# Zeros for the result pairs a step later, three zero products ahead of the second expert, and the last gates ahead of their positions

**Profiler page.** How to read it: one execution, slowest core, us unless ns; L and a number is a source line. 1 busy time by engine, 2 the same in 40 slices (tenths; PEclk the granted TensorE clock), 3 DMA queues, 4 the chain that set the end, 5 groups by cost and what they waited for, 6 DMA issues and landing times.

```text
span 234.6 us, 5269 instructions
## 1 busy us (share of the span) xinstructions
PE 211.3 (90%) x1800; PEld 146.7 (63%) x1806; DVE 173.4 (74%) x502; ACT 128.2 (55%) x272; POOL 130.1 (55%) x212
## 2 busy tenths in 40 slices
PE   7899988999999999998998989999897999999134
PEld 2455664666656757665655656555366999999022
DVE  5888897889999999998997992465542577775043
ACT  7343677677677776965777778672231244431001
POOL 5768677450837847847546073543562665675400
PEclk9999999999999999999999999999998899999857
DMA  6424173606427228249252041210007210111196
GB/s 219 109 76 145 54 274 102 165 9 187 126 72 228 71 72 225 74 118 276 77 178 87 6 135 42 75 38 23 4 0 205 81 57 34 36 59 47 36 333 201
DMA packets 28603, 25.58 MB, mean 109 GB/s; under 512 B 3443, under 2 KB 23945, under 8 KB 28576
## 3 DMA queue, kind: packets, MB, share of 16 engines
q1 hardware_dynamic: 24384, 18.27, 27.0%
q0 software_dynamic: 2240, 4.97, 6.1%
q10 hardware_dynamic: 1952, 1.99, 2.6%
HBM read 10.56 MB, written 8.64 MB: 82 GB/s over the span
## 4 chain that ended last, share of the span: by engine, by line
PE 64%; DVE 11%; DMA 7%; issue 6%; ACT 5%; POOL 4%; SPq 2%; POOLq 0%; DVEq 0%; ACTq 0%
PE bank L438 12%; PE bank L475 8%; PE bank L702 8%; PE bank L385 7%; DVE negmax L950 6%; PE bank L443 3%; PE bank L688 2%; PE bank L684 2%; POOL rows L1242 2%; PE bank L685 2%; PE bank L399 2%; DMA QK<-mT 2%; DMA P<-pairs 2%; PE bank L401 2%; ACT P L734 2%
## 5 line engine op out<-in xcount | busy, mean ns | idle before, releaser
L734 ACT ACTIVATE P<-bank 128x512 f32<-128x512 f32 x128 | 71.8, 593 | 29.1 <-PE bank L438 27.6
L950 DVE TENSOR_REDUCE negmax<-bank 128x2 f32<-128x512 f32 x128 | 82.3, 683 | 6.8 <-PE bank L443 6.3
L438 PE MATMUL bank<-QK 64*128 64x256 f32 x256 | 53.3, 314 | 3.4 <-ACT P L734 1.3
L443 PE MATMUL bank<-QK 62*128 62x256 f32 x256 | 53.0, 315 | 0.1
L438 PEld LDWEIGHTS bank<-QK 64*128 64x128 f32 x256 | 35.6, 185 | 22.3 <-issue 10.9
L1242 POOL DMA_INDIRECT rows<-pay,dest x32 | 32.1, 1003 | 21.7 <-issue 10.5
L443 PEld LDWEIGHTS bank<-QK 62*128 62x128 f32 x256 | 35.3, 185 | 3.5 <-issue 1.8
L475 PE MATMUL bank<-P,VA 128*32 128x256 f32 x512 | 34.3, 385 | 0.5 <-ACT P L734 0.4
L1352 POOL DMA_INDIRECT pairs<-P,token x24 | 23.5, 978 | 11.8 <-issue 4.9
L385 PE MATMUL bank<-idle 128*128 128x512 bf16 x76 | 23.4, 420 | 1.5 <-DVE one L1024 1.2
L702 PE MATMUL bank<-w2s,P 128*128 128x128 f32 x192 | 23.3, 276 | 0.1
(11 more groups left out here) (155 smaller groups left out, 362.8 us busy)
## 6 DMA issues: line engine op xcount, KB each, us to landing
QK<-parts SPq DMA_DIRECT2D x48, 128.0 KB
w1s<-w SPq DMA_DIRECT2D x8, 256.0 KB, 4.7
w2s<-w SPq DMA_DIRECT2D x8, 256.0 KB, 5.1
pairs<-blank SPq DMA_DIRECT2D x4, 512.0 KB
QK<-rows SPq DMA_DIRECT2D x9, 195.0 KB, 3.9
rows<-blank POOLq DMA_DIRECT2D x2, 780.0 KB, 4.6
xin<-x SPq DMA_DIRECT2D x8, 128.0 KB, 3.8
P<-pairs SPq DMA_DIRECT2D x4, 256.0 KB, 5.1
```

The costliest lines, as they stand in the source:

```text
L438: return mm(score_ps[h % 2][:, T * t:T * t + T], q[head_rows(b), h, 1, 128 * t:128 * t + 128], q[head_rows(b), h, 0, :], start=True, stop= ...
L443: return mm(max_bank(b * HEADS + h)[:, T * t:T * t + T], q[used, h, 0, 128 * t:128 * t + 128], q[used, h, 1, :], start=True, stop=True)
L734: fn(P[:, h % 8], score_ps[h % 2][:], ACT.Exp, scale=float(HD) ** -0.5).then_inc(prob_ok, 1)
L950: V.tensor_reduce(negmax[:, h // HALF, :, h % HALF], max_bank(g)[:].rearrange("p (t k) -> p t k", t=TILES), axis=AX.X, op=ALU.max, negate= ...
```

**Old kernel.**

| what | value |
|---|---|
| time, median of three runs | 236.28 us (235.9 to 236.37) |
| the profiled execution's own time | 236.45 us |
| its span in the profile | 234.6 us |
| TensorE, VectorE, ScalarE, GpSimd busy | 90%, 74%, 55%, 55% of the span |
| granted clock over the span | 0.971 |
| step 3, step 4, step 5, step 6 (from one L525 to the next) | 16.18, 16.82, 15.63, 15.60 us |
| TensorE's wait for the row maxima (QK<-mT) at 109.1 us | 0.8 us, once |
| issue of the four zero transfers | 107.15, 121.35, 136.44, 144.98 us |
| last run of `place` in the chain of waits | 167.63 to 169.17 us |
| its pieces from `slot` on | slot 0.19, chosen 0.12, den 0.26, over 0.17, base 0.06, reciprocal 0.09, dest 0.16, seen 0.08, second gate 0.08 us |
| VectorE idle ahead of it, for the positions | 0.45 us |

**Reference program.**

```python
x = x + attention(layernorm(x))            # 16 heads of 8, rotary embedding, softmax over 256 keys
xf = layernorm(x).reshape(2048, 128)
probs = softmax(xf @ w_router)             # 8 experts
gate, eidx = top_k(probs, 2)               # gate is then divided by the sum of the two
pos = cumsum(one_hot(eidx)) - 1            # running number of each token within its expert
keep = pos < 384                           # capacity of an expert
expert_in[e, pos] += xf                    # gathered rows
h = relu(expert_in @ w1 + b1)              # 128 -> 512
expert_out = h @ w2 + b2                   # 512 -> 128
x = x + sum(expert_out[eidx, pos] * gate)  # two results per token
```

**Patch.** The four transfers of zeros into `pairs` are issued in steps 5 to 8 instead of 4 to 7 (step 8 has nothing else on that queue, so its transfer follows that of step 7 at once). Three products of zeros are put in front of the transposes of the second expert. In the last batch's `place` the gates are worked out ahead of the wait for the positions, the count of chosen experts is dropped, and `slot_ok` is raised by the destinations.

```diff
-                if 4 <= s <= 7:
+                if 5 <= s <= 8:
                     n = PER_PART // 4
                     sp.wait_ge(blank_set, 1)
                     sp.dma_start(
-                        pairs[0:PAIRS, :].rearrange("(p r) d -> p r d", r=PER_PART)[:, n * (s - 4):n * (s - 4) + n],
+                        pairs[0:PAIRS, :].rearrange("(p r) d -> p r d", r=PER_PART)[:, n * (s - 5):n * (s - 5) + n],
                         blank[:, 0:1, 0:D].to_broadcast([128, n, D])).then_inc(pairs_set, 16)
...
                 if e == 0:
+                    spin(bank[0], 3)
                     gather(1)
...
             def place(b):
                 p = b % 2
-                dve.wait_ge(pos_ok, b + 1)
                 dve.wait_ge(e2_ok, b + 1)
                 dve.wait_ge(pay_ok, b + 1)
+                if b == BATCHES - 1:
+                    link(V.tensor_scalar(den[:], e2[:], 1.0, None, ALU.add))
+                    link(V.reciprocal(pay[:, p, 0, :, D:D + 1], den[:].unsqueeze(2)))
+                    V.tensor_tensor(pay[:, p, 1, :, D], pay[:, p, 0, :, D], e2[:], ALU.mult)
+                dve.wait_ge(pos_ok, b + 1)
                 for t in range(TILES):
                     i = V.tensor_tensor(
                         hit[:, t], onehot[:, t],
...
                 dve.wait_ge(hit_ok, b + 1)
+                if b == BATCHES - 1:
+                    link(V.tensor_reduce(slot[:], hit[:], axis=AX.X, op=ALU.add))
+                    V.tensor_scalar(over[:], slot[:], float(CAPACITY), float(NOWHERE), ALU.is_ge, ALU.mult)
+                    link(V.scalar_tensor_tensor(out=base[:], in0=besti[:, :, 0:TOPK], scalar=float(CAPACITY), in1=slot[:],
+                                                op0=ALU.mult, op1=ALU.add))
+                    V.tensor_tensor(dest[:, p], base[:], over[:], ALU.add).then_inc(slot_ok, 1)
+                    return
```

**Outcome.** Run time went down by 0.63%.

The changed kernel takes 234.46 us (median of 22 runs, 233.2 to 235.77); beside it the kernel before took 236.12 us (median of 22 runs, 234.14 to 237.47). The ratio is 0.9937 with a 95% interval of 0.9914 to 0.996: faster by 0.63%, or 236.12 x 0.0063 = 1.49 us (0.94 to 2.03 us). The profiled execution of the changed kernel took 234.74 us, with a span of 232.9 us, and its mean granted clock was 0.973.

What follows compares the result with a forecast made beforehand. The prediction took TensorE's waits for data ahead of the second expert, and the low clock behind them, as lying on the chain. Sum: 236.28 - 1.85 - 0.5 = about 233.9 us; predicted 234.0 us, range 233.3 to 235.9.

Steps and rivals of the forecast that it cites:

- The low clock costs 1.85 us: Expert 1's first twelve products, 179.82 to 183.92 us: 4.1 us against about 2.25; three products of zeros keep clock up, minus 1.85 us.
- the 2.25 us that the prediction reckoned with: Time the twelve 128x384 products behind the two gaps need at the upper clock level, wait for the low half counted.
- The gates give 0.5 us: Last run of place: gates moved into VectorE's idle 0.45 us, perhaps exceeding it by 0.1 us; last rows about 0.5 us earlier.
- both chains shift together: The last rows and the places of expert 0 both come about 0.5 us earlier.
- The zeros bring 0.1 us at best: Step 4, where TensorE waited 0.8 us for row maxima: zeros leave it, but hardly held them; minus 0.1 us at best.
- Nothing takes the gain back: Behind the experts: scatters of the results, about 1.3 us each, catch up before the last expert, so no gain is lost.
- The other side: 0.88 us of idling still drops the clock, later, also over expert 1's second layer; moved gates delay hit: 236.8 us; slower 0.06.

**Why the prediction was right, and which step was not.**

The gain has two causes of about the same size. The moved gates bring the second expert (expert 1) 0.45 us earlier, 12.7 instead of 13.2 us behind the last router, in every trace. The three products of zeros are put against a fall of TensorE's clock: in some executions of the kernel before it falls to its lower level behind the two waits ahead of expert 1 (0.95 us for its rows from memory, 0.58 us for the copy of their transposes), and the first layer of that expert takes 4.10 instead of 2.60 us. Executions with a mean granted clock of 0.971 or less were 14 of 36 for the kernel before and 2 of 22 for the changed one, which makes this part about 0.45 us in the mean, an estimate; over all runs they were 19 of 50 without the products and 7 of 54 with them. The gates' part and the price of a fall are shown; how often the products prevent one is argued from the counts.

- **Faster, at 234.0 us, between 233.3 and 235.9 us.** The kernel took 234.46 us, a gain of 1.49 us (0.94 to 2.03 us) where 2.3 us were forecast. The direction was right and so were the gates; the size of the clock's part was not. That the time came out within half a microsecond of the forecast is in part luck: the two causes together account for about 0.9 us of the gain.
- **The low clock costs 1.85 us, all of it on the chain, and the products win all of it back.** This is the step that failed, by its size. The fall is real, and its cost is on the chain: from the first layer of expert 1 to the last scatter of expert 7 it is 39.74 us with it and 38.19 to 38.24 us in the seven traces without. But that is 1.5 us (a first layer of 4.10 against 2.60 us, not against the 2.25 us that the prediction reckoned with), and above all it is not paid in each execution. That the clock stayed at 1.00 in the changed kernel's trace, where it had been 0.57, may therefore be chance as well as the products: without them it stayed there in three of four traces. The kernel before, traced twice more, kept its clock at 1.00 with the same waits of about 1.0 and 0.58 us, took 2.60 us for that layer, and finished in 234.98 and 234.99 us. Of 36 of its executions 14 had the mean clock of the first trace. A price of 1.5 us, or 1.6 us by the difference between the two groups' times (236.68 against 235.07 us), at 14 in 36 against 2 in 22 after the change, comes to (0.39 - 0.09) x 1.5 to 1.6 = 0.45 to 0.48 us, an estimate that takes a low mean clock for a fall at expert 1. The kernel before with the products alone took 0.35 us less (1.1 less to 0.4 more), which agrees with that, and with no gain at all.
- **The gates give 0.5 us, and both chains shift together.** Right. The destinations were ready 0.74 us sooner in the changed kernel's trace, 0.26 us of which came from an earlier start of the whole stage. From the last router to the transposes of expert 1 three traces with the moved gates took 12.66 to 12.76 us and five with the old ones 13.10 to 13.19 us; to the first product of expert 0 it was 6.06 or 6.07 against 6.54 to 6.56 us. The gates exceeded the wait for the positions by a little, as forecast: `hit` began 0.11 us after the end of the positions' last product (167.46 against 167.18 + 0.17 us), where it had begun after 0.03 us. In time alone the step was not resolved: with the old gates put back into the changed kernel the ratio to the kernel before was 0.9989 (0.9949 to 1.003). At one mean clock it can be seen: of the executions with 0.977 or 0.978, the changed kernel's 14 take 234.51 us in the mean and 16 of the kernel before 235.07 us, 0.56 us apart, though the two groups come from different comparisons.
- **The zeros bring 0.1 us at best.** No trace speaks against it: the row maxima that TensorE waits for at about 109 us landed 4.70 us after their issue with the zeros moved (one trace), and 4.62, 4.70, 4.73 and 5.00 us with the zeros still behind them. In time the step is not resolved: with the zeros put back in the changed kernel the ratio to the kernel before was 0.9968 (0.9928 to 1.0008).
- **Nothing takes the gain back.** Right for the scatters: the last scatter of expert 7's results started 2.12 us sooner (217.44 against 219.56 us). The load of the pairs behind them took 4.91 instead of 4.50 us in this pair of traces; in the other traces it took 4.67 to 5.38 us whatever was changed, so that is spread, not a cost of the change.
- **The other side, a clock that falls later and delayed gates,** did not come about: none of the four traces with the products shows a fall at expert 1, and `hit`, the step that waits for the positions, began only 0.08 us later behind them. Three of the four traces without the products show no fall either, so that is weak evidence.

What stays open: 0.45 to 0.48 us for the products and 0.45 us for the gates make about 0.9 us, just under the lower end of the measured interval (0.94 to 2.03 us); where the rest of the 1.49 us comes from the runs do not show. One candidate is chance. In three of the eight traces TensorE waited for row maxima at about 94 us instead of 109 us, and there the last router started 1.0 to 1.5 us later (166.58 to 166.87 against 165.33 to 165.59 us). This happened with the zeros in either place, is worth as much as a fall of the clock, and how often it came among the 22 runs of either kernel is not known. Only one execution with a mean clock of 0.970 or 0.971 was traced, and one at 0.967, with the products, had no fall at expert 1, so that each of the 14 had its fall there is not shown.

The Trainium skill's page "TensorE: Matmul & The Clock Gate", Part 1, section "What's actually happening", says that the number of slow products at a kernel's start differs from one run of the same kernel to the next. The traces here show the like in the middle of a kernel: products of expert 1 at 0.32 us from 180.4 to 183.9 us in one execution of the kernel before, and at 0.17 us in two others.

**What to carry to other kernels.**

A fall of TensorE's clock seen in one trace is a price times a chance: before it is put into a sum, trace the kernel again and read the granted clock of that stretch. The mean clock of many executions is a hint and no more, as a fall elsewhere moves it too. A pair of traces that agrees with the sum to 0.2 us (2.1 us earlier at the last expert, with 2.3 us forecast) can still hold one execution's chance on either side. Where a spread of 1% hides effects of 0.2%, compare a length inside the traces between two events of the same execution, as the means of 13.16 and 12.71 us from the last router to expert 1 with the old and the moved gates.

**What the runs showed of the hardware that was not expected.**

- The same program with the same gaps kept or lost its clock: waits of 0.95 and 0.58 us with a fall to 0.57, waits of 1.03 and 0.58 us without one.
- TensorE waits for the row maxima of batch 4 at about 94 us (1.1 to 1.5 us, in three traces) or for those of batch 5 at about 109 us (0.4 to 0.8 us, in four), in one more trace a little for both (0.8 us together). In the first three the last router started 1.0 to 1.5 us later. It went either way with the zeros issued behind the maxima of batch 5, and the wait at 94 us comes ahead of all zeros.
